# Graph layer with batch norm and layer norm: in the last stage, stores of y issued by SyncE between the loads, and x rows asked for one unit later

### What is the reference?

```python
scores = x.mean(axis=1) @ router_w + router_b
top1 = jnp.argmax(scores, axis=-1)
support = jnp.einsum('bnh,bhk->bnk', x, expert_w[top1])
out = jnp.einsum('bnm,bmk->bnk', adj, support)
# mean and variance of out over all graphs of one expert, then
y = relu((out - mean[top1]) * rsqrt(var[top1] + 1e-5) * gamma[top1] + beta[top1])
return layernorm(x + y, axis=-1)
```

### Which lines change?

In the tail, SyncE issues every store of y. Its line for a unit was: wait until the unit is turned, load the slot's next `out` pieces, and for each half wait until y is stored and load the next x rows. It now is: wait until turned, load the `out` pieces, for each half wait until y is ready and store it, and then, for the slot of the unit before, wait until its y is stored and load its next x rows. ScalarE only normalises.

```diff
-                for s in (4, 5):
-                    sp.wait_ge(tile_turned, (s - 3) * TILES)
+                def store_unit(n, s, pair):
+                    for h in range(2):
+                        sp.wait_ge(y_ready, n * 2 + (h + 1))
+                        store_rows(sp, pair + h, s, h)
+
+                def reload_rows(s, pair, stored):
+
+                    for h in range(2):
+                        sp.wait_ge(y_stored[s][h], stored)
+                        load_rows(pair + h, s, h)
+
+                for n, s in ((0, 4), (1, 5)):
+                    sp.wait_ge(tile_turned, (n + 1) * TILES)
                     for i in range(2):
                         load_out(2, s % 2, s, i)
-                    for h in range(2):
-                        sp.wait_ge(y_stored[s][h], 16)
-                        load_rows(2 * s + h, s, h)
+                    store_unit(n, s, 4 * last + 2 * n)
+                    if n == 1:
+                        reload_rows(4, 2 * 4, 16)
                 with sp.Fori(0, CYCLES - 1) as i:
                     for s in range(SLOTS):
                         sp.wait_ge(tile_turned, i * (SLOTS * TILES) + (2 + s + 1) * TILES)
                         for n in range(2):
                             load_out(i * 3 + (3 + s // 2), s % 2, s, n)
-                        for h in range(2):
-                            sp.wait_ge(y_stored[s][h], i * 16 + (32 if s > 3 else 16))
-                            load_rows(i * (2 * SLOTS) + (2 * SLOTS + 2 * s + h), s, h)
+                        store_unit(i * SLOTS + (2 + s), s, i * (2 * SLOTS) + 2 * s)
+                        if s == 0:
+                            reload_rows(SLOTS - 1, i * (2 * SLOTS) + 2 * (SLOTS - 1), i * 16 + 16)
+                        else:
+                            reload_rows(s - 1, i * (2 * SLOTS) + (2 * SLOTS + 2 * (s - 1)), i * 16 + (32 if s - 1 > 3 else 16))
                 i = CYCLES - 1
+                reload_rows(SLOTS - 1, i * 2 * SLOTS + 2 * (SLOTS - 1), i * 16 + 16)
                 for s in range(SLOTS):
-                    for h in range(2):
-                        sp.wait_ge(y_ready, (i * SLOTS + 2 + s) * 2 + (h + 1))
-                        store_rows(sp, i * 2 * SLOTS + 2 * s + h, s, h)
+                    store_unit(i * SLOTS + 2 + s, s, i * 2 * SLOTS + 2 * s)
...
-                def normalise_and_store(n, s, h, pair):
-                    normalise(n, s, h)
-                    act.wait_ge(y_ready, n * 2 + (h + 1))
-                    store_rows(act, pair, s, h)
...
                 with act.Fori(0, CYCLES - 1) as i:
                     for s in range(SLOTS):
                         for h in range(2):
                             relu_piece(i + (s + 1) // SLOTS, (s + 1) % SLOTS, h)
-                            normalise_and_store(i * SLOTS + (2 + s), s, h, i * (2 * SLOTS) + (2 * s + h))
+                            normalise(i * SLOTS + (2 + s), s, h)
```

More of the change, by code:

```diff
@@ L715, in _ @@
                     relu_last(5, n).then_inc(relu_done, 1)
-                normalise_and_store(0, 4, 0, 4 * last)
+                normalise(0, 4, 0)
                 act.wait_ge(bn_ready, 3)
                 relu_piece(0, 0, 0)
-                normalise_and_store(0, 4, 1, 4 * last + 1)
+                normalise(0, 4, 1)
                 relu_piece(0, 0, 1)
                 for h in range(2):
-                    normalise_and_store(1, 5, h, 4 * last + 2 + h)
+                    normalise(1, 5, h)
                 with act.Fori(0, CYCLES - 1) as i:
```

### What did one profiled run look like?

One profiled execution on the slowest core, in us unless ns is written; L12 is line 12 of the kernel. 1 busy time (PEld: TensorE's weight loads), 2 busy tenths in 40 slices (PEclk: granted clock), 3 DMA queues, 4 the chain that ended last, 5 costly groups with the idle time before them and its releaser, 6 DMA issues.

```text
span 2908.7 us, 37120 instructions
## 1 busy us (share of the span) xinstructions
PE 2647.2 (91%) x11843; PEld 2214.6 (76%) x11843; DVE 2521.5 (87%) x2819; ACT 1666.8 (57%) x1825; POOL 201.8 (7%) x283
## 2 busy tenths in 40 slices
PE   8999999999999999999999999999999999444444
PEld 7888888888888888888888888888888887444343
DVE  8998989898989898989898988989898987877777
ACT  4454554555454655465546464555555556777776
POOL 1000000000000000000000000000000001111111
PEclk9999999999999999999999999999999999676766
DMA  6645454455545454545454545454554535999997
GB/s 196 160 151 126 150 119 155 115 173 115 173 110 149 131 158 123 138 137 136 139 127 151 119 149 128 139 125 151 118 169 115 159 116 237 388 427 427 427 427 323
DMA packets 192333, 528.97 MB, mean 182 GB/s; under 512 B 15986, under 2 KB 77618, under 8 KB 160562
## 3 DMA queue, kind: packets, MB, share of 16 engines
q1 hardware_dynamic: 156898, 341.46, 35.2%
q0 software_dynamic: 18432, 67.12, 12.6%
q10 hardware_dynamic: 16976, 120.07, 10.0%
HBM read 398.56 MB, written 130.02 MB: 182 GB/s over the span
## 4 chain that ended last, share of the span: by engine, by line
PE 84%; DVE 7%; ACT 5%; issue 2%; POOL 1%; DMA 1%; ACTq 0%; SPq 0%; DVEq 0%; POOLq 0%
PE acc L430 83%; DVE x_piece L1066 3%; ACT x_piece L700 3%; DVE ln_stats L1069 2%; PE acc L509 1%; ACT out L679 1%; ACT out_piece L679 1%; ACT zT L679 1%; POOL ln_mean_etc L407 1%; DMA l<-in_x 1%; ACTq L253 0%; DVE ln_mv L1074 0%; POOL ln_mean_etc L410 0%; DVE l L761 0%; DVE ln_mean_etc L1079 0%
## 5 line engine op out<-in xcount | busy, mean ns | idle before, releaser
L430 PE MATMUL acc<-t_hi,s_hi 128*128 128x512 f32 x3584 | 1394.8, 389 | 0.4 <-DVE t_lo L801 0.4
L430 PE MATMUL acc<-t_lo,s_hi 128*128 128x512 f32 x3584 | 1394.3, 389 | 0.0
L430 PE MATMUL acc<-t_hi,s_lo 128*128 128x512 f32 x3584 | 1394.2, 389 | 0.0
L430 PEld LDWEIGHTS acc<-t_hi,s_hi 128*128 128x128 f32 x3584 | 672.7, 188 | 141.3 <-DVE t_lo L801 0.8
L430 PEld LDWEIGHTS acc<-t_hi,s_lo 128*128 128x128 f32 x3584 | 672.7, 188 | 139.7
L430 PEld LDWEIGHTS acc<-t_lo,s_hi 128*128 128x128 f32 x3584 | 672.7, 188 | 139.4
L798 DVE TENSOR_TENSOR s_lo<-l,s_hi 128x1024 fp32r<-128x1024 f32 x384 | 467.7, 1218 | 234.8 <-ACT s_hi L555 233.7
L555 ACT ACTIVATE s_hi<-l 128x1024 fp32r<-128x1024 f32 x384 | 404.6, 1054 | 334.4 <-PE acc L430 322.2
L574 ACT ACTIVATE t_hi<-zT 128x1024 fp32r<-128x1024 f32 x192 | 201.4, 1049 | 121.3 <-DVE zT L761 121.3
L745 DVE STREAM_TRANSPOSE adjT<-adj_raw 128x1024 f32<-128x1024 f32 x120 | 258.1, 2151 | 0.0
L574 ACT ACTIVATE t_hi<-adjT 128x1024 fp32r<-128x1024 f32 x192 | 201.7, 1051 | 87.3 <-DVE adjT L761 86.2
(11 more groups left out here) (112 smaller groups left out, 1935.1 us busy)
## 6 DMA issues: line engine op xcount, KB each, us to landing
out<-in_x POOLq DMA_DIRECT2D x128, 512.0 KB, 5.4
l<-in_L_gnn_expert_w SPq DMA_DIRECT2D x64, 1024.0 KB, 5.3
x_piece<-in_x SPq DMA_DIRECT2D x64, 1024.0 KB, 27.5
l<-in_x SPq DMA_DIRECT2D x63, 1024.0 KB, 6.1
adj_raw<-in_adj SPq DMA_DIRECT2D x480, 128.0 KB, 4.1
outT_scratch<-out ACTq DMA_DIRECT2D x60, 1024.0 KB, 4.9
out_y<-x_piece ACTq DMA_DIRECT2D x52, 1024.0 KB, 8.9
zT<-outT_scratch SPq DMA_DIRECT2D x20, 1024.0 KB, 28.8
```

Source lines behind the costliest of these rows:

```text
L430: last = pe.matmul(acc[bank_set][:, i, :], st[q][:, t, rows], mv[q][:, t, :], start=(first and t == 0 and n == 0), stop=(close and t == 1 ...
```

### How fast was the old version?

| what | value |
|---|---|
| time, median of 3 runs | 2911.03 us (2910.3 to 2911.26) |
| the profiled execution: its time / its span | 2910.42 us / 2908.7 us |
| busy over the span: PE, DVE, ACT, POOL | 91%, 87%, 57%, 7% |
| moved by DMA from 2460 us to the end | 180.34 MB |
| rate by slices of 11.2 us from 2460 us, the first five | 369, 299, 320, 399, 426 GB/s |
| the same, the last five | 422, 429, 245, 175, 187 GB/s |
| x rows of the last unit asked for at | 2836.38 us |
| x rows of the last unit first read by VectorE at | 2889.55 us |
| issue to landing in the tail, median: y store of ScalarE, x rows, `out` pieces | 8.9, 29.9, 28 to 34 us |

### What was expected?

The tail was taken as bound by transfers, slightly behind the chain (2892 us alone): 2460 + 422 for bytes + 13 lost = 2895 us in the span, plus 2 us from span to time, forecast 2897 us, between 2890 and 2910.

### Faster or slower?

New time over old: 0.9956, so close to no change.

The changed kernel takes 2898.33 us (2897.76 to 2899.04, five runs) against 2911.03 us (five runs too): 12.7 us less, ratio 0.9956 with a 95% interval of 0.9945 to 0.9968. Its profiled execution has a span of 2896.9 us, 11.8 us less than before. Up to the tail almost nothing moved; the x rows of slots 2 and 3, loaded just ahead of the tail, were asked for at 2458.00 us instead of 2457.18 us, so the tail itself, counted from there, is 12.6 us shorter.

What follows compares the result with a forecast made beforehand.

Steps and rivals of the forecast that it cites:

- the two bounds: In the tail: the unit-by-unit chain alone gives a time of 2892 us; the transfers end at 2895 us in the span.
- a term of the transfers' sum: Start of the tail: 13 us lost against 427 GB/s, 8 us as before and up to 5 more for later rows.
- the stated distance between the bounds: End of the tail: transfers end some 3 us behind the chain, 2895 us in the span against a time of 2892.
- The main cause: Tail: ScalarE's store between normalising and relu leaves it idle 0.68 us; without it a unit takes 13.18 instead of 13.96 us.
- The chain's term: Tail loop: 24 units each 0.78 us shorter, 18.7 us, at most some 19 us with the two units ahead.
- The transfers as a second bound: Tail: 180.34 MB from 2460 us on take 422 us at 427 GB/s; with 13 us lost they end at 2895 us.
- A step in it that failed: Start of the tail: x rows asked for a unit later lose up to 5 us more of transfers, for two pieces.
- The loads of the last unit: End of the tail: they land near 2865 us against a need at 2871 us, just in time.
- One queue is enough for the full rate: Tail: SyncE's queue alone carries loads and stores at full rate; with stores on SyncE it had moved 421 GB/s.
- The strongest rival: Tail: SyncE's in-order waits starve DMA or delay rows; 5% less rate, 21 us more, 2918 us; slower overall had chance 0.10.

### Why was the prediction right, and where it was not?

The forecast was 2897 us with a range of 2890 to 2910; measured were 2898.3 us, against 2911.0 us before. The cause and the two bounds were right; a term of the transfers' sum and the stated distance between the bounds were wrong, and part of the closeness is luck.

**The main cause.** Before, ScalarE waited for its own normalising, issued the y store and only then began the relu that the next unit waits for: 0.68 us idle in every unit, on the chain that sets the unit (a unit has two stores, but the wait behind only one of them lies on the chain). With the stores on SyncE the relu starts 2.28 us after the start of the normalising ahead of it instead of 3.05 us, 0.77 us sooner, and the mean unit falls from 13.97 to 13.22 us. The last six units of the kernel before, where SyncE already issued the stores, had 13.18 us. Three runs isolate it. With the rows asked for later but the stores left on ScalarE the time was 2910.68 us and the unit 13.95 us. With the stores on SyncE but the rows as before, units took 13.2 us as long as the loads made ahead lasted. And with half of each `out` piece left out of the loads (from unit 6 on), the kernel before still took 2910.68 us, so its transfers held nothing.

**The chain's term, 24 units at 0.78 us, 18.7 us.** Right in kind, a little too large: the two unit lengths were read from one pair of rows each, and the means over 23 units differ by 0.75 us, so 24 units give 17.9 us. The last store left 17.2 us earlier in the span, 18.1 us counted from the start of the tail.

**The transfers as a second bound, some 3 us behind the chain.** The bound held and is what kept the kernel from 2893 us. The 3 us did not: they set the transfers' end at 2895 us, a position in the span, against 2892 us for the chain, which is a time and about 2 us longer than its span. In like units the forecast's own numbers are 2897 against 2892, 5 us apart, and that is about what the runs gave. The end came at 2896.9 us in the span, 9.7 us after the last store was issued; before, with DMA far from full, it had come 4.3 us after. With half of each `out` piece left out, the changed kernel took 2892.68 us with the same chain. The bound is worth 5.6 us.

**A step in it that failed.** The forecast said that rows asked for a unit later would lose DMA up to 5 us more at the start of the tail. The opposite happened. Windows from 2460 to 2500 us, the last number GB/s, of the kernel before, of the changed kernel, and of the kernel before with only the rows asked for later:

```profile
2460.00:2500.00 40.00, 17.61 (x100) 16.32 (x100) 33.87 (x67) 32.78 (x42) 5.50 (x13) 0.74 0.89 337
2460.00:2500.00 40.00, 17.82 (x100) 16.54 (x100) 33.94 (x68) 33.69 (x45) 5.46 (x11) 0.75 0.93 359
2460.00:2500.00 40.00, 17.95 (x100) 16.45 (x100) 33.88 (x67) 32.78 (x43) 5.57 (x12) 0.68 0.98 378
```

Before, SyncE stood waiting for this unit's store there, with no loads issued behind it. So 13 us of loss, 8 as before and 5 more, were put in where about 6.4 us occurred, (427 - 359) x 40 / 427. Against that stand two things that the sum left out: the mean rate from 2500 to 2892 us was 424 and not 427 GB/s, 2.8 us, and some 4 us pass between the time when DMA is no longer full and the end of the span. 2460 + 180.78 MB / 427 GB/s + 6.4 + 2.8 gives 2892.6 us for the bytes, and with those 4 us the 2896.9 us. That the end was within 2 us of the forecast is luck: a loss that was too large covered terms that were missing.

**The loads of the last unit, landing at 2865 us against a need at 2871, just in time.** They were in time, with somewhat more room: the two x rows of the last unit were asked for at 2854.04 and 2856.5 us and landed 10.2 us later, at 2864.2 and 2866.7 us. VectorE read the first at 2872.29 us, after an idle time that PE ended, and nothing in the tail of the changed kernel waited for a load.

**One queue is enough for the full rate.** It was, 426 GB/s midway with everything on SyncE. The Trainium skill says in "DMA: Bandwidth & Descriptors", section "Issuing engines are not separate DMA queues", that transfers of all issuers run on the same 16 DMA engines and that several issuers only save sequencer time, which is usually small. The trace agrees on the rate: 426 GB/s from one queue, 427 from two. Small it was as well, 0.34 us an issue; but on the chain, and with the wait ahead of it, it was 0.68 us in every unit. The Trainium skill, same page, section "Where 436 GB/s comes from", puts the ceiling of the SBUF ports at 435.2 GB/s and says that for transfers between HBM and SBUF the HBM side binds, at about 358 GB/s. The 427 GB/s measured here are 98% of the first and above the second; the measurement decides.

**The strongest rival, DMA run dry by SyncE waiting in line, 2918 us.** It did not happen, and what keeps it away is the half of the change that brings nothing by itself. With the stores on SyncE and the rows asked for in their old place the kernel took 2972.24 us: DMA fell to 352 GB/s and units grew to 17.9 us. The rival was real and worse than priced: it put 5% on the rate, and 352 GB/s are 18% less than 427. In the changed kernel SyncE waits for the stores of the unit before, and behind them two x rows, two `out` pieces and this unit's two stores already stand in the queue. The two edits are worth -12.7 us together, 0 (later rows) and +61 us (stores) alone, 0 being 2910.68 us against 2911.03.

What stays open: how the 0.68 us divides between the wait for the normalising and the issue, as neither was put back by itself; and how the 3 us per unit that DMA lost with the stores on SyncE and the rows asked for at once divide between a store's landing and SyncE's next issue.

### What carries over to other kernels?

- Look at what a compute engine does between two instructions of the chain: a transfer issued there costs its issue and its wait in every round, and an engine that has no compute can do it if its own line has room.
- Moving stores onto the queue that also loads makes a store wait behind the loads. Whoever then waits for that store needs other transfers queued behind it; waiting for the store of one round earlier did that here.
- When a change shortens the chain, work out the end of the transfers too, by bytes over the rate: here it was 5.6 us later than the chain allows. Fewer bytes moved it; asking for loads so that the start of the tail loses less (6.4 us there) might as well, which was not tried.

### What did the runs show of the hardware that was not expected?

- A wait for a store that leaves one 1 MB store in the queue let DMA fall to 209 GB/s for a time and cost about 3 us in each unit (six transfers of 1 MB in 17.6 instead of 14.7 us); the single 1 MB store left, 2.5 us at the full rate, did not cover the time from the landing of the first to the next load's first bytes.
- DMA's busy share did not tell how much room there was. From 2500 to 2840 us the kernel before with half of each `out` piece moved 374 GB/s at a share of 1.00, and the changed kernel with the same pieces and shorter units moved 391 GB/s at 0.99; whole pieces moved 427 GB/s at 1.01. So the first was not at its limit. Why the share stands so high, and whether pieces of 4 KB per partition have a limit below that of 8 KB, was not tried.
